# A two-layer graph attention kernel: the last x1 group handed over on the chip, layer-1 wh kept in the stream ring, x1 loaded per quarter

## The diff under test

Eight fewer steps are packed ahead of the first chunk, and slightly more per chunk (19/5); centring, squaring and the variance of x1 come one step later. The x1 loads of the first three quarters each wait for their own two ring slots only. Layer 1's `wh` lies in the second half of the ring, and layer 1's first unit is unpacked right after the last chunk of layer 0. The last group's x1 is written by VectorE straight into `xall[1]`; ScalarE copies it to `y_tile0` for the store to DRAM, and only the other half of the fourth quarter is loaded. VectorE's work on the fourth quarter is interleaved with the projections of quarters 1 and 2.

```diff
-    FIRST = 56
+    FIRST = 48
-    CENTRED = 9
+    CENTRED = 10
     def packed_before(n):
-        return min(ALL, FIRST + n * 15 // 4)
+        return min(ALL, FIRST + n * 19 // 5)
-        wh = work_f[:, 0:TILES * F].rearrange("p (t f) -> p t f", t=TILES)
+        whs = (work_f[:, 0:TILES * F].rearrange("p (t f) -> p t f", t=TILES),
+               stage_f[:, TILES * F:2 * TILES * F].rearrange("p (t f) -> p t f", t=TILES))
...
 # SyncE
             def load_x(L, q0, q1):
                 for q in range(q0, q1):
+                    if L == 1:
+                        sp.wait_ge(packed, ALL + 2 * (q + 1))
                     sp.dma_start(xall[L][:, q * QT:(q + 1) * QT, :], src[:, q * QT:(q + 1) * QT, :]).then_inc(x_in[q], 16)
...
-            sp.wait_ge(packed, ALL + RING)
             when_unsafe(sp, 0, lambda: replace(0, 0, EARLY, 1))
             load_x(1, 0, EARLY)
             move(0, LGROUPS[0] - 2)
-            move(0, LGROUPS[0] - 1)
-            when_unsafe(sp, 0, lambda: replace(0, EARLY, 4, 2))
-            load_x(1, EARLY, 4)
+            half = slice(EARLY * QT, TILES - BIG)
+            when_unsafe(sp, 0, lambda: replace_tiles(0, half, 2))
+            sp.wait_ge(packed, ALL + 2 * TILES // QT)
+            sp.dma_start(xall[1][:, half, :], tiles_of(x1[:, :])[:, half, :]).then_inc(x_in[EARLY], 16)
+            last = slice(TILES - BIG, TILES)
+            sp.dma_start(x_tile0[:, :, :], tiles_of(x)[:, last, :]).then_inc(xt_in, 16)
+            flag = unsafe_flag(sp, 0)
+            sp.wait_ge(y_ready, LGROUPS[0])
+            sp.dma_start(tiles_of(x1[:, :])[:, last, :], y_tile0[:, :, :]).then_inc(y_stored, 16)
+            with sp.If(flag > 0):
...
+            sp.sem_inc(x_checked, 1)
 # ScalarE, between the layers
             tanh(0, LGROUPS[0] - 1)
+            act.wait_ge(last_y, 1)
+            act.wait_ge(y_stored, (LGROUPS[0] - 1) * 16)
+            nc.scalar.copy(y_tile0[:, :, :], xall[1][:, TILES - BIG:TILES, :]).then_inc(y_ready, 1)
             rectify(1, QB, EARLY * QB)
 # VectorE: centre(1, 3) also waits for x_checked; in prepare(0) the converts of
 # steps 24 to 31 are no longer a block of their own, split(i) has 24+6i to 29+6i
-                        for s in range(32 + 6 * i, 38 + 6 * i):
+                        for s in range(24 + 6 * i, 30 + 6 * i):
                             convert(s)
...
-                if first:
-                    if L == 0:
-                        words_of(1)
-                    unpack(L, 0, 0, 0, 8)
+                if first and L == 0:
+                    words_of(1)
+                    unpack(0, 0, 0, 0, 8)
...
-                            elif c == CENTRED + 2 * EARLY:
-                                variance(1, 0)
...
+            variance(1, 0)
             invert_std(1, 0)
+            unpack(1, 0, 0, 0, 8)
             for step in range(5):
                 finish(0, LGROUPS[0] - 1, step)
             dve.wait_ge(chunk_used, LAYER[1] + TOG)
             take_wh(1, 0)
-            for step in (6, 5, 7):
+            for step in (6, 5):
                 finish(0, LGROUPS[0] - 1, step)
-            for i in range(1, EARLY):
-                take_wh(1, i)
+            dve.wait_ge(finish_step, LGROUPS[0] * FINISH)
+            nc.vector.tensor_tensor(xall[1][:, TILES - BIG:TILES, :], hneg0[:, :, :], tmp0[:, :, :], ALU.add
+                                    ).then_inc(last_y, 1)
+            dve.sem_inc(sums_free, 1)
+            take_wh(1, 1)
             centre(1, EARLY)
+            take_wh(1, 2)
             spread_of(1, EARLY)
             variance(1, 1)
             invert_std(1, 1)
```

More of the change, by code:

```diff
@@ L74, in gat2_kernel @@
     SLICES = ((0, 0), (0, 2), (2, 5), (5, 8))
-    CENTRED = 9
+    CENTRED = 10
     SQUARED = CENTRED + 2
-    assert PACE == 4 and FIRST == 56 and ALL >= 2 * RING
+    assert PACE == 4 and FIRST == 48 and ALL >= 2 * RING
     assert all(c % TOG == 0 and u == CPU * ct and BLOCK == ct * gt * P
@@ L89, in words_at @@
     def words_at(n):
-        if n < LAG:
-            return [FIRST // STEPS - 1] if n == LAG - 1 else []
-        return [s // STEPS for s in steps_at(n - LAG) if s % STEPS == STEPS - 1]
+        return [] if n < LAG else [s // STEPS for s in steps_at(n - LAG) if s % STEPS == STEPS - 1]
     def own_tiles(L, g, c):
@@ L308, in gat2_kernel @@
         y_ready = sem("y_ready")
+        last_y = sem("last_y")
+        x_checked = sem("x_checked")
         xt_in = sem("xt_in")
@@ L361, in tail_row_done, with unsafe_flag @@
                 eng.wait_ge(chunk_used, chunk(1, LAST, CHUNKS[1] - 1) + (TOG + 1))
+        def unsafe_flag(eng, L):
+            eng.wait_ge(unsafe_ready, L + 1)
+            return eng.value_load(unsafe[0:1, L:L + 1], min_val=0, max_val=2)
         def when_unsafe(eng, L, body):
-            eng.wait_ge(unsafe_ready, L + 1)
-            flag_value = eng.value_load(unsafe[0:1, L:L + 1], min_val=0, max_val=2)
+            flag_value = unsafe_flag(eng, L)
             with eng.If(flag_value > 0):
@@ L443, in general, with tiles_of, replace_tiles @@
                     settled(sp)
+            def tiles_of(rows):
+                return rows.rearrange("(t p) f -> p t f", p=P)
             def replace(L, q0, q1, nth):
-                rows = slice(q0 * QT * P, q1 * QT * P)
+                replace_tiles(L, slice(q0 * QT, q1 * QT), nth)
+            def replace_tiles(L, tiles, nth):
+                rows = slice(tiles.start * P, tiles.stop * P)
                 sp.dma_start(dst_of[L][rows, :], y_general[L][rows, :]).then_inc(gen_fixed[L], 16)
@@ L465, in _ @@
             move(0, LGROUPS[0] - 2)
-            move(0, LGROUPS[0] - 1)
-            when_unsafe(sp, 0, lambda: replace(0, EARLY, 4, 2))
-            load_x(1, EARLY, 4)
+            half = slice(EARLY * QT, TILES - BIG)
[8 more added lines that the diff above has]
+            with sp.If(flag > 0):
+                sp.wait_ge(y_stored, LGROUPS[0] * 16)
+                replace_tiles(0, last, 3)
+                sp.dma_start(xall[1][:, last, :], tiles_of(x1[:, :])[:, last, :]).then_inc(gen_fixed[0], 16)
+                sp.wait_ge(gen_fixed[0], 64)
+            sp.sem_inc(x_checked, 1)
             store_s(1)
@@ L735, in centre @@
                 dve.wait_ge(x_in[q], 16 * (L + 1))
+                if L == 1 and q == EARLY:
+                    dve.wait_ge(x_checked, 1)
                 link(nc.vector.tensor_reduce(mean[:, t], xall[L][:, t, :], AX.X, ALU.add))
@@ L774, in take_wh @@
                     t = bass.ds(b * GT, GT)
-                    nc.vector.tensor_tensor(wh[:, t, :], got[:, :, 0:F],
+                    nc.vector.tensor_tensor(whs[L][:, t, :], got[:, :, 0:F],
                                             rstd[:, t].unsqueeze(2).to_broadcast((P, GT, F)), ALU.mult)
@@ L785, in prepare @@
                 nc.vector.tensor_reduce(tops[:, 1:2], minus_d[:, :], AX.X, ALU.max).then_inc(dmax_part, 1)
-                if L == 0:
-                    for s in range(24, 32):
-                        convert(s)
                 nc.vector.tensor_scalar(steep_d[:, :], sd[:, :, 1], STEEP, None, ALU.mult)
@@ L826, in split @@
                         for e in range(2):
-                            nc.vector.tensor_tensor(rest[:, e, k, :, :], wh[:, t, :],
+                            nc.vector.tensor_tensor(rest[:, e, k, :, :], whs[L][:, t, :],
                                                     dg[:, e, t].unsqueeze(2).to_broadcast((P, SB, F)),
@@ L1287, in prepare @@
                 nc.tensor.transpose(psum[0:TILES, TURN[L], 0:P], sd[:, :, 0], ident[:, :]).then_inc(s_turn, 1)
-                if L == 0:
-                    for s in range(24, 32):
-                        pack(s)
                 for k in range(TILES // 8):
                     ins = nc.tensor.matmul(psum[:, PROJ[L] + 1, 0:8 * F], ones[:, :],
-                                           wh[:, k * 8:(k + 1) * 8, :].rearrange("p t f -> p (t f)"),
+                                           whs[L][:, k * 8:(k + 1) * 8, :].rearrange("p t f -> p (t f)"),
                                            start=k == 0, stop=k == TILES // 8 - 1)
@@ L1297, in prepare @@
                 if L == 0:
-                    for s in range(32, FIRST):
+                    for s in range(24, FIRST):
                         pack(s)
@@ L1315, in general @@
                             t = c * LT + k
-                            ins = nc.tensor.matmul(psum[:, 2, 0:F], probs_t[:, k, :], wh[:, t, :],
+                            ins = nc.tensor.matmul(psum[:, 2, 0:F], probs_t[:, k, :], whs[L][:, t, :],
                                                    start=t == 0, stop=t == TILES - 1)
```

## The program it belongs to

```python
def gat(h, adj, Wh_of, a1, a2):
    Wh = Wh_of(h)                                    # 8192 x 64
    e = leaky_relu((Wh @ a1)[:, None] + (Wh @ a2)[None, :], 0.2)
    att = softmax(where(adj > 0, e, -9e15), axis=1)  # 8192 x 8192
    return elu(att @ Wh)

h = relu(layernorm(x));  x1  = x  + gat(h, adj, lambda h: h @ W0, ...)
h = relu(layernorm(x1)); out = x1 + gat(h, adj, lambda h: h @ W1.T, ...)
```

## Baseline

| | before |
|---|---|
| median of three runs | 1324.39 us (1323.88 to 1324.44) |
| the profiled execution: time, span | 1318.93 us, 1317.1 us |
| mean granted TensorE clock | 0.953 |
| VectorE busy (share of the span) | 1210.8 us (92%) |
| TensorE matmul busy | 1133.8 us (86%) |
| ScalarE busy | 1116.1 us (85%) |
| GpSimd busy | 329.5 us (25%) |
| adjacency stream, 512 DMAs of 256 KB | 15.7 us median from issue to landing |

### One profiled run, no edit

How to read it: one execution, slowest core, us unless ns; L and a number is a source line. 1 busy time by engine, 2 the same in 40 slices (tenths; PEclk the granted TensorE clock), 3 DMA queues, 4 the chain that set the end, 5 groups by cost and what they waited for, 6 DMA issues and landing times.

```text
span 1317.1 us, 47768 instructions
## 1 busy us (share of the span) xinstructions
PE 1133.8 (86%) x20810; PEld 1101.6 (84%) x20810; DVE 1210.8 (92%) x2207; ACT 1116.1 (85%) x1347; POOL 329.5 (25%) x520
## 2 busy tenths in 40 slices
PE   2729999989899899998996753999999999999997
PEld 2529999989898898998996632999899989999997
DVE  7699989989899998999997879989999999999997
ACT  2286998989989889898995647999999999999995
POOL 4445654545454443544430000000000000000000
PEclk9868999999999999999997985999999999999999
DMA  9999999999999999999995020000101010000001
GB/s 168 212 222 208 210 215 210 208 215 210 214 210 209 215 206 214 197 210 213 209 208 93 17 59 0 2 27 2 35 2 34 2 35 10 26 16 21 18 3 25
DMA packets 126832, 158.47 MB, mean 120 GB/s; under 512 B 58912, under 2 KB 59040, under 8 KB 126624
## 3 DMA queue, kind: packets, MB, share of 16 engines
q0 software_dynamic: 73728, 134.25, 54.8%
q1 hardware_dynamic: 52896, 21.11, 7.0%
HBM read 285.25 MB, written 4.26 MB: 220 GB/s over the span
## 4 chain that ended last, share of the span: by engine, by line
PE 37%; DVE 20%; DMA 16%; issue 14%; ACT 4%; POOL 1%; DVEq 0%; ACTq 0%; POOLq 0%
PE psum L1350 35%; DMA stream<-in_adj_dram 16%; DVE toggle L991 5%; DVE work L996 4%; DVE work L960 4%; DVE stream L729 2%; PE psum L1242 2%; ACT stream L594 2%; ACT toggle L577 2%; DVE toggle L973 1%; PE psum L1330 1%; POOL stream L671 1%; DVE work L827 1%; DVE parts_d L837 0%; DVE parts_g L837 0%
## 5 line engine op out<-in xcount | busy, mean ns | idle before, releaser
L577 ACT ACTIVATE toggle<-s_row,steep_d 128x1024 uint8<-128x1024 f32 x907 | 962.0, 1163 | 82.6 <-PE psum L1350 81.9
L1350 PE MATMUL psum<-parts_d,toggle 128*128 128x130 f16 x8192 | 971.3, 222 | 54.8 <-DVE work L996 54.1
L1350 PE MATMUL psum<-parts_g,work 128*128 128x130 f16 x8192 | 970.6, 221 | 0.0
L1350 PEld LDWEIGHTS psum<-parts_d,toggle 128*128 128x128 fp8e4 x8192 | 797.8, 98 | 61.4 <-DVE work L996 55.0
L1350 PEld LDWEIGHTS psum<-parts_g,work 128*128 128x128 fp8e4 x8192 | 805.4, 98 | 6.6 <-issue 1.9
L671 POOL DMA_DIRECT2D stream<-in_adj_dram x512 | 328.2, 660 | 340.2 <-PE psum L1242 319.0
L991 DVE TENSOR_TENSOR toggle<-work,toggle 128x1024 int32<-128x1024 int32 x256 | 311.7, 1218 | 16.4 <-ACT toggle L577 13.6
L996 DVE TENSOR_TENSOR work<-work,toggle 128x1024 int32<-128x1024 int32 x256 | 311.3, 1216 | 0.8
L729 DVE TENSOR_SCALAR stream<-stream 128x1024 bf16<-128x1024 bf16 x512 | 210.4, 425 | 39.7 <-DMA stream<-in_adj_dram 38.4
L960 DVE TENSOR_SCALAR work<-words 128x512 uint16<-128x512 uint16 (+2 forms) x640 | 198.7, 367 | 1.0 <-PE psum L1350 0.8
L1242 PE MATMUL psum<-pack_w,stream 128*128 128x8 bf16 x4096 | 128.7, 166 | 43.5 <-DVE stream L729 41.1
(11 more groups left out here) (134 smaller groups left out, 317.7 us busy)
## 6 DMA issues: line engine op xcount, KB each, us to landing
stream<-in_adj_dram POOLq DMA_DIRECT2D x512, 256.0 KB, 15.7
s_row<-s_scratch SPq DMA_DIRECT2D x16, 512.0 KB, 5.8
toggle<-in_x_dram SPq DMA_DIRECT2D x4, 512.0 KB, 7.0
x_tile<-in_x_dram SPq DMA_DIRECT2D x8, 256.0 KB, 17.6
x_scratch<-y_tile SPq DMA_DIRECT2D x8, 256.0 KB, 15.5
stream<-x_scratch SPq DMA_DIRECT2D x4, 512.0 KB, 5.4
stream<-x_scratch SPq DMA_DIRECT2D x8, 256.0 KB, 4.1
out_dram<-stream SPq DMA_DIRECT2D x7, 256.0 KB, 2.6
```

What stands on the lines that cost most here:

```text
L577: ins = nc.scalar.activation(tog[L][:, c % TOG, j, :], row, ACT.Relu, scale=STEEP, bias=steep_d[:, t:t + 1])
L1350: ins = nc.tensor.matmul(psum[:, bank, COLS[third]:COLS[third + 1]], mask.bitcast(FP8), parts[e][:, t, :, :].rearrange("p k h -> p (k h)") ...
```

## On the chip

New time over old: 0.9921, so faster.

The changed kernel takes 1312.24 us in the median of five runs (1308.83 to 1313.78), the kernel before 1324.16 us beside it (1320.30 to 1324.44): a ratio of 0.9921, with a 95% interval from 0.9903 to 0.9939.

A forecast was written before the change was run, and what follows sets the result against it. The prediction took VectorE to set layer 0's pace, with the adjacency stream close to a second limit. It summed 9.0 + 2 - 1 + 2.8 + 1.4 = 14.2 us off 1324.4, so 1310 us, 8 in 10 between 1304 and 1317.

The forecast's parts named there:

- The gap behind the last convert: Layer 0, VectorE after the last convert: the 9.04 us idle for x1's first quarter all comes back, 9.0 us.
- contention: End of layer 0's stream: quarter loads share the DMA engines with the last adjacency pieces, 1 us taken off.
- The eight converts moved out of the preparation: Layer 0: same work later, but a given step meets a chunk about 0.6 further on, 2 us gained.
- The first unpack of layer 1: Before layer 1's first mask: moved up, its 2.78 us fits VectorE's 3.81 us wait for the last sums, 2.8 us gained.
- The handover: Last x1 between layers: waits of 2.31 and 1.12 us removed, about 2 us lost to ScalarE's copy, 1.4 us net.
- thinner lead: Start of layer 0: 48 steps packed ahead of the first chunk; reckoned under the 2 us gain, feared to starve the stream.
- strongest way to the other side: Early x1 loads and 48-step lead return 9 us as stream waits, ScalarE's copy outweighs handover: about 1328 us; slower 0.05.

## Review

### Why the prediction was right, and the step of it that was wrong

The kernel became some 10.5 us faster (by the ratio of 0.9921) mainly because VectorE no longer idles 9.04 us for the first quarter of x1 behind the last convert of the adjacency stream; packing only 48 steps of the stream ahead of the first chunk instead of 56 lost some 4 to 6 us of that again.

The forecast of 1310 us, between 1304 and 1317, held 1312.24. Its sum of 14.2 us was 3.7 too large against the 10.5 measured, and the parts were off further than that: by the ratios the loads per quarter gave 3.4 more than the 8 us reckoned for them, and the fewer steps packed ahead 7.8 less than their 2. That the total still fell into the range is in part luck, as the two misses offset each other.

**The gap behind the last convert (9.0 us, less 1 for contention): right, and somewhat small.** VectorE had idled 9.04 us until 713.70 for the first quarter of x1, because all three loads waited for the whole ring to be packed. After the change nothing is idle there (713.55). In the kernel before, with only the loads split per quarter and centring one step later, the time was 1310.40 us against 1322.26, 11.4 us less by the ratio (95% interval 9.0 to 13.9). It is the main cause of the gain. How much of it the later centring would have brought without the split, no run shows; where centring was later and the loads unsplit, 5.31 us of waiting were left. Nor does a run show the 1 us taken off for contention between the loads and the stream: the last convert came at 703.87 with the early loads, 704.24 without.

**The eight converts moved out of the preparation (2 us gained): wrong in sign.** The step was that they are the same work later, and that a given step of the stream then meets a later chunk. That holds only if the stream itself comes as before, and it doesn't. A ring slot is loaded again only after its convert and its packing. The kernel before did these eight converts, paced by their arrival, between 49.94 and 59.1 us, while VectorE would otherwise have waited for GpSimd's reduction. Without them VectorE idles 9.22 us, the first mask operation comes only 0.8 us sooner, and the next loads are issued at 67.35 instead of 58.33 us. The DMA share falls to 0.69 between 100 and 110 us, and 1.7 MB less is moved from 40 to 140 us (19.7 against 21.4); at the 210 GB/s that the stream has after that, that is 8 us by estimate. The last convert came 6.6 us later, and the last chunk that begins ahead of it 5.1 us later. The kernel before with 48 steps packed ahead, the eight converts moved and centring one step later was 3.6 us slower (1325.36 against 1322.26 us, ratio 1.0014 to 1.0040). The whole change with 56 steps packed ahead and the eight converts back where VectorE waits for the reduction took 1305.21 us, by the ratios 5.8 us less than with 48, though the two intervals just overlap. So a term of +2 was one of about -4 to -6.

How that loss divides between the number of steps and the idle wait for the reduction is shown in bytes, not in time. With 48 steps and the wait filled by eight converts, nothing was missing before 100 us, but the DMA share fell to 0.40 between 100 and 110 us (1.4 MB less than before) and the last convert came at 710.37; with 56 steps and the wait idle, 0.6 MB was missing before 100 us and nothing after, and the last convert came at 708.88. The totals don't tell: 1309.23 us, within the noise of the whole change, and runs scattered from 1306.51 to 1316.48. Only the kernels with 56 steps and the wait filled had their last convert near 704 us. The number of steps and the pace per chunk (15/4 or 19/5) were always changed together.

**The first unpack of layer 1 (2.8 us): right.** With this unpacking put back behind the split of `wh` into parts, the whole change took 3.2 us more by the medians (1315.41 against 1312.24), and a wait of 2.82 us for the sums came back where the unpacking had stood.

**The handover (1.4 us net): right.** VectorE writes the last group's x1 straight into the ring's memory, and ScalarE copies it for the store. From the last mask operation of layer 0 to the first of layer 1 it took 64.5 us with this handover in and the unpacking put back, and 66.0 in the kernel before with only the loads per quarter and the later centring: 1.5 us, from one trace each. Both sides of the account are in the trace: the waits of 2.31 us for the reload and 1.12 us for its square went away, and a wait of 2.15 us for the projection came, behind ScalarE's copy.

Taken one after the other by the ratios, the loads per quarter gave 11.4 us, handover and unpacking together 4.9 (0.9914 to 0.9877), and the thinner lead took 5.8. These add up to 10.5 by the way they are formed; the check from outside is that unpacking and handover, measured apart, come to 3.2 + 1.5 = 4.7.

The prediction's strongest way to the other side was that a thinner lead starves the stream, early x1 loads hold it up, and ScalarE's copy costs more than the handover saves. The first happened, at about half of the 9 us feared; the other two did not.

### What to carry to other kernels

Work that paces itself by arriving data, inside a wait that has to be waited anyway, costs next to nothing there, and taking it out frees as little: eight converts gone, and the first mask came 0.8 us sooner. Where a ring feeds a transfer that runs at its limit, converts moved later can delay the loads behind them, and what the DMA engines do not move early is missing at the end (1.7 MB here); so count the bytes landed, stretch by stretch, before calling moved work neutral. A load that waits for a whole buffer to fall free is worth splitting by the parts that fall free first, and its first use worth moving a step later: together they removed a wait of 9.04 us here.

### What the runs showed of the hardware

The first reduction across partitions on GpSimd is slow to begin. In layer 0 of the changed kernel it ran at 58.21 us, 8.8 us after VectorE had its input ready. GpSimd was idle for 8.62 us of that, put down to "issue", which is time in which it waits for nothing that the profile shows; it was 7.88 us in the kernel before, and 8.05 in the whole change with 56 steps packed ahead. The reduction itself took 0.37 us. In layer 1 the same instruction made VectorE wait 0.40 us. The Trainium skill, in GPSIMD Engine Reference, section 2.1 (Instruction dispatch), puts a code load of about 6 us, without an instruction that shows in the profile, on the first call to a freshly loaded kernel. The trace agrees in that the first call alone is late, and shows more, 8.62 us; no run here shows that it was such a load.

The x1 quarters took 14.9 us in the median from issue to landing beside the running stream, in the changed kernel, and 5.4 us after its end, in the kernel before, as the DMA issues list them:

```profile
stream<-x_scratch SPq DMA_DIRECT2D x3, 512.0 KB, 14.9
```

```profile
stream<-x_scratch SPq DMA_DIRECT2D x4, 512.0 KB, 5.4
```

The Trainium skill, in DMA: Bandwidth & Descriptors, section Queues, rings and completion order, has each DMA engine take turns between the queues that have work for it. The traces agree in that the loads landed, later than alone, while the stream went on: in the kernel before with the loads per quarter and centring one step later, its last convert came at 703.87 us against 704.24.
